# Weighing values in pairs of chunks in a two-layer graph attention kernel

**Trace summary.** How to read it: one execution, slowest core, us unless ns; L and a number is a source line. 1 busy time by engine, 2 the same in 40 slices (tenths; PEclk the granted TensorE clock), 3 DMA queues, 4 the chain that set the end, 5 groups by cost and what they waited for, 6 DMA issues and landing times.

```text
span 2438.9 us, 52577 instructions
## 1 busy us (share of the span) xinstructions
PE 2336.6 (96%) x15168; PEld 1681.8 (69%) x15168; DVE 1923.3 (79%) x4968; ACT 1978.6 (81%) x4648; POOL 1564.8 (64%) x2014
## 2 busy tenths in 40 slices
PE   6999999999999999996799999999999999999997
PEld 4677677676677676773567777776776777767775
DVE  4888888888888888876578787877888787887876
ACT  4888888888888888885588887888878888788875
POOL 6333443433434443412599998899988999899986
PEclk9999999999999999998899999999999999999999
DMA  5444444544544445433344244533544244433432
GB/s 158 109 115 112 126 111 129 132 111 109 132 112 117 120 111 135 125 83 108 95 122 110 63 123 109 135 78 83 135 109 130 59 108 119 125 104 69 124 79 66
DMA packets 168810, 268.24 MB, mean 110 GB/s; under 512 B 26192, under 2 KB 78416, under 8 KB 168528
## 3 DMA queue, kind: packets, MB, share of 16 engines
q1 hardware_dynamic: 168528, 264.87, 41.7%
HBM read 88.61 MB, written 25.17 MB: 47 GB/s over the span
## 4 chain that ended last, share of the span: by engine, by line
PE 45%; ACT 3%; issue 2%; POOL 2%; DVE 1%; SPq 0%; DMA 0%; DVEq 0%; ACTq 0%; POOLq 0%
PE m_ps L822 16%; PE t_ps L925 14%; PE o_ps L877 7%; PE s_ps L908 6%; ACT probs L618 1%; PE m_ps L860 1%; PE m_ps L838 1%; POOL halves L495 1%; POOL halves L500 1%; PE m_ps L833 1%; ACT h L537 0%; DVE pt L788 0%; ACT pt L606 0%; ACT at_hi L549 0%; SPq L372 0%
## 5 line engine op out<-in xcount | busy, mean ns | idle before, releaser
L806 DVE CUSTOM_DVE_ANT_0 masked<-s_ps,bias 128x512 f32<-128x512 f32 x1536 | 1050.2, 686 | 281.9 <-PE s_ps L908 241.1
L618 ACT ACTIVATE probs<-masked,neg_max 128x512 f32<-128x512 f32 x1536 | 1105.4, 720 | 180.4 <-DVE neg_max L806 167.3
L925 PEld LDWEIGHTS t_ps<-ident,probs 128*128 128x128 f32 x6144 | 723.7, 141 | 506.6 <-ACT probs L618 309.1
L925 PE MATMUL t_ps<-ident,probs 128*128 128x128 f32 x6144 | 953.7, 277 | 40.1 <-ACT probs L618 24.9
L606 ACT ACTIVATE pt<-t_ps 128x512 f32<-128x512 f32 x896 | 531.8, 594 | 194.7 <-PE t_ps L925 184.1
L908 PE MATMUL s_ps<-qk_stack 96*128 96x512 f32 x1536 | 666.3, 434 | 8.0 <-DVE neg_max L806 8.0
L495 POOL TENSOR_TENSOR halves<-masked 128x256 f32<-128x256 f32 x768 | 547.1, 733 | 93.0 <-DVE neg_max L806 75.5
L788 DVE COPY pt<-t_ps 128x512 f32<-128x512 f32 x640 | 438.3, 685 | 89.0 <-PE t_ps L925 87.8
L500 POOL TENSOR_TENSOR halves<-halves 128x512 f32<-128x512 f32 (+2 forms) x576 | 475.7, 826 | 45.2
L877 PE MATMUL o_ps<-pt,v_sb 128*32 128x512 f32 x3072 | 407.9, 604 | 1.7 <-issue 1.7
L486 POOL TENSOR_TENSOR x<-x,update 128x512 f32<-128x512 f32 x48 | 61.7, 1286 | 526.6 <-DVE update L757 526.6
(11 more groups left out here) (76 smaller groups left out, 2845.0 us busy)
## 6 DMA issues: line engine op xcount, KB each, us to landing
qk_stack<-qk_parts SPq DMA_DIRECT2D x1152, 128.0 KB, 2.4
bias<-in_adj_dram SPq DMA_DIRECT2D x32, 1024.0 KB, 8.2
x_next<-in_x_dram SPq DMA_DIRECT2D x64, 192.0 KB, 3.1
x<-in_x_dram SPq DMA_DIRECT2D x64, 192.0 KB, 3.0
between_dram<-x SPq DMA_DIRECT2D x64, 192.0 KB, 2.1
x_next<-between_dram SPq DMA_DIRECT2D x64, 192.0 KB, 3.3
x<-between_dram SPq DMA_DIRECT2D x64, 192.0 KB, 3.1
out_dram<-x SPq DMA_DIRECT2D x64, 192.0 KB, 4.0
```

The lines of the kernel that those rows point to most:

```text
L618: nc.scalar.activation(probs[:, n % 4, :], masked[:, n % 4, :], ACT.Exp, bias=neg_max[:, g.slot(), u, t:t + 1], scale=-1.0, accum_out=sums ...
L806: nc.vector.tensor_tensor_reduce(out=masked[:, n % 4, :], in0=s_ps[:, n % 2, :], in1=bias[:, g.slot(), t, :], scale=negate, scalar=BIG, op ...
L925: last = nc.tensor.transpose(t_ps[:, n % T_BANKS, c * P:(c + 1) * P], probs[:, n % 4, c * P:(c + 1) * P], ident[:])
```

**Timings so far.**

- time, median of 3: 2441.2 us
- profiled execution: 2440.71 us, span 2438.9 us
- TensorE matmuls: 2336.6 us busy, 96% of the span
- VectorE: 1923.3 us, 79%
- ScalarE: 1978.6 us, 81%
- GpSimd: 1564.8 us, 64%
- TensorE in the steady part of layer 0 (40 to 1130 us): 1078.46 of 1090 us
- TensorE in the steady part of layer 1 (1230 to 2380 us): 1130.55 of 1150 us
- GpSimd in the same part of layer 1: 1039.79 of 1150 us

**Computes.**

```python
h = jnp.maximum(_layernorm(x, axis=-1), 0.0)
x = x + attention0(h, adj)      # scores = q k^T / sqrt(32) + beta * adj, -9e15 where adj <= 0
h = jnp.maximum(_layernorm(x, axis=-1), 0.0)
x = x + attention1(h, adj)      # scores = q k^T / sqrt(384) + 2 * adj, then @ Wo.T + bo
# attention: q, k, v = projections of h
#            probs = softmax(scores); out = probs @ v, by head
```

**Patch.** The four chunks of a group are issued at steps 20, 20, 24 and 24 behind its start, and not at 19, 21, 23 and 25. The table of side tasks is placed anew for both layers, with other first steps, shares per step and banks; the tasks themselves are the same. The other lags stay.

```diff
--- before.py
+++ after.py
@@ -56,7 +56,7 @@
 
 
 
-LAG_WEIGH = (19, 21, 23, 25)
+LAG_WEIGH = (20, 20, 24, 24)
 LAG_COPY, LAG_OUT, LAG_NORM = 26, 29, 31
 
 
@@ -119,11 +119,11 @@
 
     if layer == 0:
         add("qk", 3, 0, 0, 0, (3, 3, 3))
-        add("value", 2, 0, 0, 6, (3, 0, 3, 0, 3))
+        add("value", 2, 0, 0, 5, (3, 0, 3, 0, 3))
         add("qk", 4, 0, 1, 11, (3, 2, 2, 2))
         add("turn_out", 2, -1, 0, 13, (1,))
-        add("qk", 5, 0, 2, 15, (3, 2, 2, 2))
-        add("value", 3, 0, 0, 16, (4, 0, 5))
+        add("value", 3, 0, 2, 15, (5, 0, 4))
+        add("qk", 5, 0, 0, 16, (4, 0, 5))
         add("turn_h", 0, 1, 1, 19, (1,))
         add("turn_h", 1, 1, 0, 21, (1,))
         add("turn_h", 2, 1, 1, 23, (1,))
@@ -131,36 +131,36 @@
         add("qk", 0, 1, 0, 28, (5, 0, 4))
         add("turn_out", 0, 0, 1, 29, (1,))
         add("qk", 1, 1, 2, 31, (3, 3, 3))
-        add("value", 0, 1, 0, 34, (3, 0, 3, 0, 3))
-        add("qk", 2, 1, 1, 42, (3, 0, 3, 0, 3))
-        add("value", 1, 1, 2, 43, (3, 0, 3, 0, 3))
-        add("turn_out", 1, 0, 0, 45, (1,))
+        add("value", 0, 1, 0, 35, (3, 0, 3, 0, 3))
+        add("value", 1, 1, 0, 42, (4, 5))
+        add("qk", 2, 1, 1, 44, (3, 2, 2, 2))
+        add("turn_out", 1, 0, 2, 45, (1,))
     else:
         add("qk", 3, 0, 0, 0, (3, 3, 3))
-        add("value", 0, 0, 1, 4, (5, 0, 4))
-        add("value", 1, 0, 0, 8, (5, 0, 4))
-        add("value", 2, 0, 1, 11, (5, 4))
-        add("turn_out", 2, -1, 0, 13, (1,))
-        add("qk", 4, 0, 2, 13, (3, 3, 3))
-        add("value", 3, 0, 1, 15, (3, 3, 3))
+        add("value", 0, 0, 0, 5, (5, 4))
+        add("value", 1, 0, 1, 7, (4, 0, 5))
+        add("value", 2, 0, 0, 11, (3, 3, 3))
+        add("qk", 4, 0, 2, 11, (2, 2, 2, 2, 1))
+        add("turn_out", 2, -1, 1, 13, (1,))
         add("turn_a", 0, -1, 0, 16, (1,))
-        add("qk", 5, 0, 2, 18, (3, 2, 2, 2))
-        add("turn_a", 1, -1, 0, 20, (1,))
+        add("value", 3, 0, 1, 16, (5, 4))
+        add("turn_a", 1, -1, 2, 18, (1,))
+        add("qk", 5, 0, 0, 19, (4, 0, 5))
         add("turn_a", 2, -1, 1, 22, (1,))
-        add("turn_h", 0, 1, 0, 23, (1,))
-        add("turn_a", 3, -1, 2, 24, (1,))
+        add("turn_h", 0, 1, 2, 23, (1,))
+        add("turn_a", 3, -1, 0, 24, (1,))
         add("turn_h", 1, 1, 1, 25, (1,))
-        add("turn_h", 2, 1, 0, 26, (1,))
-        add("project", 0, -1, 2, 27, (4, 5))
-        add("turn_h", 3, 1, 1, 28, (1,))
-        add("turn_out", 0, 0, 0, 29, (1,))
-        add("project", 1, -1, 1, 31, (5, 4))
-        add("qk", 0, 1, 2, 31, (4, 0, 5))
-        add("qk", 1, 1, 0, 34, (3, 0, 3, 0, 3))
-        add("project", 2, -1, 1, 40, (4, 0, 5))
-        add("project", 3, -1, 0, 43, (4, 5))
-        add("turn_out", 1, 0, 1, 45, (1,))
-        add("qk", 2, 1, 2, 46, (5, 4))
+        add("turn_h", 2, 1, 2, 26, (1,))
+        add("project", 0, -1, 0, 27, (4, 5))
+        add("turn_out", 0, 0, 1, 29, (1,))
+        add("turn_h", 3, 1, 2, 29, (1,))
+        add("qk", 0, 1, 0, 31, (5, 4))
+        add("qk", 1, 1, 1, 33, (5, 4))
+        add("project", 1, -1, 0, 37, (4, 5))
+        add("project", 2, -1, 1, 41, (3, 3, 3))
+        add("qk", 2, 1, 2, 42, (2, 2, 2, 2, 1))
+        add("turn_out", 1, 0, 0, 45, (1,))
+        add("project", 3, -1, 1, 46, (4, 5))
     tasks.sort()
     for bank in range(M_BANKS):
         mine = [steps for steps, _, _, _, b in tasks if b == bank]
```

**Forecast.** TensorE, busy 96% of the span, was taken to bound the kernel nearly everywhere. The sum was 2441 minus 45 saved, plus 15 of new waits, about 2411 us, 8 times in 10 between 2390 and 2433.

**After the run.** Run time went up by 2.1%.

The changed kernel took 2491.43 us (median of six runs, 2487.97 to 2492.82) against 2440.96 us before; the ratio is 1.0206, with a 95% interval of 1.0192 to 1.0219. The 50 us lie in both layers: from the first scores matmul of layer 0 to its last went from 1095.4 to 1128.5 us, and of layer 1 from 1233.7 to 1249.4 us (both from the starts of the scores matmuls in the trace). The granted clock is 1.00 in the steady parts of both kernels.

The account below looks back on a forecast made before the run.

Parts of the forecast that it names:

- The saving: TensorE's steady steps: a second chunk directly behind the first adds 0.86 to 0.94 us, not 1.13; 36 to 52 us in all.
- The other side's case: Adjacent chunks don't overlap; pairs save only the switch, 10 us, uneven steps cost 25: 2456 us; slower by over 0.2%: 0.08.
- the price of unevenness: Ahead of the transposes: long steps with a pair beside short ones bring 10 to 25 us of new waits, beside 40.1.
- a latency of about 2 us from scores to transposes: Scores reach the transposes two steps later through VectorE and ScalarE, about 2 us, which two short steps don't cover.
- The moved projections cost the same wherever they stand: Projections moved to other steps: their cost was taken as unchanged, with no term for them in the sum.
- ScalarE has 81% already: ScalarE's load, 81%, named beside the latency that short steps don't cover, for the 10 to 25 us of new waits.

**Why the prediction was wrong.**

The prediction was 2411 us, faster; the kernel took 2491.4 us against 2441.0. Below, a pair is two chunks of weighing issued in one step, and single chunks stand in steps of their own as before.

**The saving was right in size, but only where nothing waits.** The forecast was 0.19 to 0.27 us saved per pair, 36 to 52 us for the 192 pairs. A pair costs TensorE 2.00 us and two chunks apart 2.26. With the pairs alone, on the old table of side tasks, two stretches of layer 1 with two pairs each got 0.54 us shorter each, 0.27 per pair. By my estimate that is 0.27 x 192 = 52 us of TensorE's own work. The other side's case, that two chunks in a row don't overlap at all, did not come: the second costs 0.87 us where one alone costs 1.13. On the drain between tilings the Trainium skill, "TensorEngine Tiling (Array Packing)", section Key Properties, says that changing the tiling mode drains TensorE; the trace agrees in direction, since the second chunk of a pair, which needs no change, costs 0.87 us and the first 1.13.

**The term that failed is the price of unevenness,** put at 10 to 25 us of new waits ahead of the transposes. With about 52 us saved and 50 us lost, the waits and other losses that came are about 102 us, by the difference. With the pairs alone, on the old table, the kernel took 2464.2 us against 2441.8, so there they are about 74 us. The prediction named the place (short steps behind a pair, and a latency of about 2 us from scores to transposes) but took the latency for a fixed one that starts with the scores. It isn't: the way goes through ScalarE's queue, where the copy of the tile two steps back stands ahead of the exponential, and that copy waits for transposes that come only behind the pair.

**The main cause is that ScalarE runs dry during a pair in layer 0 and is then late for the transposes behind it.** The pairs alone made layer 0 longer by 30.7 us, the largest single part of the 50, and layer 1 shorter by 8.2. A pair holds TensorE 1.86 us between a step's scores and its transposes. It shows in two ways:

- In steps 19 to 29 of layer 0 ScalarE was busy 14.47 of 14.78 us before. TensorE was no longer the limit there, although it was busy 14.24 us. With pairs the stretch takes 15.98 us, 1.23 more per graph (about 20 us over 16 graphs), and ScalarE idles 1.20 us per graph in it, where it idled 0.07. All of this idle time is ahead of copies that wait for transposes. With single chunks in this group alone, and pairs in the others, the kernel took 2444.95 us in place of 2464.2: 19.2 us of the 22.4 gone. There the pairs of the other two groups still cost layer 0 11.1 us and save layer 1 8.3.
- In the steps beside the other pairs ScalarE idles 1.53 us at the pair of step 40 of the changed kernel, its exponential starts 1.19 us behind the start of the transposes, and the next even tile's transposes come 0.95 us behind their scores in place of 0.32. When ScalarE copied the odd tiles and VectorE the even ones, so that the exponential runs beside the pair, the kernel with pairs got 0.71 us per graph faster in steps 3 to 11 and 0.54 in steps 35 to 43. Pairs in place of single chunks, which had cost 0.23 and 0.27 us there, now saved 0.24 and 0.27.

Over the whole kernel that edit turned the pairs from a cost of 22.4 us (2464.2 against 2441.8) to a gain of 17.1 (2456.7 against 2473.8), but about 32 us of this turn are the single chunks getting slower and 7.5 the pairs getting faster. In steps 19 to 29 the edit moved VectorE's copy behind work that waits for ScalarE, and TensorE waits 1.25 us per graph for that copy, with pairs and without. Its granted clock then falls to half for 3.4 us in 6 of the 16 graphs, with pairs and without. So the edit shows the cause for the steps of the second point only; for steps 19 to 29 it is shown by the kernel with single chunks in that group.

That an engine takes its work in program order is stated for ScalarE, VectorE and GpSimd by the Trainium skill, "PSUM — Partial Sum Buffer", section Engine vs sequencer instructions ("ScalarE/VectorE/GpSimdE queues are strict FIFO"); the trace agrees, with the copy at 524.57 us and the exponential at 525.07, though VectorE had its input ready at 522.96.

**"The moved projections cost the same wherever they stand" was wrong too.** With the new table and single chunks the kernel took 2451.5 us, 9.6 more: layer 0 gained 8.2 us and layer 1 lost 13.8. Of the 13.8, 6.1 us are waits for the lower part of the transposed h, since its transposes end one step later while the projection that needs them begins where it did. The table and the pairs together cost 18 us more than the two alone add up to, about half in each layer; in steps 11 to 19 of layer 0, for example, 12.36 us with both, 11.87 with the pairs, 11.68 with the table and 11.60 before. Which waits make up these 18 us was not isolated.

**"ScalarE has 81% already" was read as an average.** It was 98% in the stretch with two of the six pairs of each graph of layer 0.

**A first theory fell as well:** that the pair hurts only by holding back the transposes. With the transposes issued ahead of the pair the changed kernel took 2482.9 us, only 8.5 less, and layer 0 got 2.7 us longer: the pair then holds back the next scores. With single chunks that order cost 11.5 us.

**What to carry to other kernels.**

Putting two like pieces together on the busiest engine saves their switches, but makes a gap for the engines that it feeds; count that gap against what those engines have in their queues just then, in order, and look for a waiting instruction ahead of a ready one. Read the busy shares by stretch and not over the span: where a second engine is full for ten steps, the first has nothing to give there, and a block of work is better put elsewhere. Work between dependent steps can be worth its place: in two empty steps behind a pair a loop of copy and exponential showed that had stayed hidden with a chunk in every second step. And when an edit turns the sign of a comparison, look at which of the two kernels moved, and in which stretch.

**What was not expected of the hardware.**

Which engine copies the even tiles of layer 0, with the same number of copies on each, moved the kernel with single chunks from 2440.8 to 2473.8 us, and the kernel with pairs from 2464.2 to 2456.7. The page's idle time ahead of transposes grew by 63.4 us (40.1 to 103.5), less than the about 102 us that were lost. Part of the difference is lost overlap: at the one wait of 0.63 us read from start to start, the view has 0.48 us of idle time. How much of the rest this makes up was not measured. And a single wait of 1.25 us per graph, for VectorE's copy, is followed by 3.4 us at a granted clock of 0.50 in 6 of 16 graphs: with single chunks and odd copies steps 19 to 29 of layer 0 take up to 17.6 us in these graphs and 16.2 in the others.
